# Order of the first loads and of one stretch of VectorE work in a residual LoRA layer

### What is the reference?

```python
result = jnp.einsum('bsd,od->bso', x, base_weight) + base_bias
A = lora_A_w[adapter_ids]
Bw = lora_B_w[adapter_ids]
h = jnp.einsum('bsd,brd->bsr', x, A)
lora_out = jnp.einsum('bsr,bor->bso', h, Bw)
x = x + (result + lora_out)
```

### What was edited?

The loads of panel 4 move from ScalarE's queue to SyncE's, which now issues, in this order: the first tile of x, panels 4 and 5, the second tile of x, the adapter numbers, the bias, panels 6 and 7 as single panels (before as one group of two), then the other two groups. GpSimd adds the identity to the first two panels ahead of its four steps on the adapter numbers. The split of the bias moves back in ScalarE's and VectorE's lists. At the end of the plain pairs, VectorE's list has both halves of `t3` and `split_h(2, 0)` ahead of the sums of x blocks for pair 3.

```diff
@@ SyncE
             load_x(0, 0, True)
+            load_w_panel(sp, PANEL_ORDER[0])
+            load_w_panel(sp, PANEL_ORDER[1])
+            load_x(0, 1, True)
             sp.dma_start(ids_in[:, :], ids.rearrange("(a n) -> a n", a=1)).then_inc(ids_landed, 16)
             sp.dma_start(bias_in[:, :], bias.rearrange("(p k) -> p k", p=P)).then_inc(bias_landed, 16)
-            load_w_panel(sp, PANEL_ORDER[1])
-            load_x(0, 1, True)
-            for g in range(1, NW // 2):
+            for n in range(2, WBUFS):
+                load_w_panel(sp, PANEL_ORDER[n])
+            for g in range(2, NW // 2):
                 load_w(sp, GROUP_ORDER[g])
@@ GpSimd
+            add_panel(0)
+            add_panel(1)
             pool.wait_ge(ids_landed, 16)
             nc.gpsimd.tensor_copy(ids_f[:, :], ids_in[:, :]).then_inc(ids_step, 1)
...
             pool.wait_ge(ids_step, 4)
-            for n in range(2):
-                pool.wait_ge(w_landed[PANEL_ORDER[n]], 16 * NQ)
-                add_identity(n)
-            for g in range(1, NW // 2):
+            add_panel(2)
+            add_panel(3)
+            for g in range(2, NW // 2):
                 pool.wait_ge(w_landed[2 * GROUP_ORDER[g]], 16 * NQ)
@@ ScalarE
-            load_w_panel(act, PANEL_ORDER[0])
...
-            act.wait_ge(bias_landed, 16)
-            nc.scalar.copy(bias_parts[:, 0, :], bias_in[:, :]).then_inc(bias_split, 1)
             high_x(0, 0, 0, False)
             high_w(0)
             high_w(1)
             high_x(0, 0, 1, False)
+            act.wait_ge(bias_landed, 16)
+            nc.scalar.copy(bias_parts[:, 0, :], bias_in[:, :]).then_inc(bias_split, 1)
@@ VectorE
             low_w(0)
             low_w(1)
-            dve.wait_ge(bias_split, 1)
-            nc.vector.tensor_tensor(bias_parts[:, 1, :], bias_in[:, :], bias_parts[:, 0, :].bitcast(F32),
-                                    ALU.subtract).then_inc(bias_split, 1)
             turn_x(0, 1, True)
             turn_w(2)
             low_x(0, 0, 1, True)
             turn_w(3)
+            dve.wait_ge(bias_split, 1)
+            nc.vector.tensor_tensor(bias_parts[:, 1, :], bias_in[:, :], bias_parts[:, 0, :].bitcast(F32),
+                                    ALU.subtract).then_inc(bias_split, 1)
@@ VectorE, end of the plain pairs
             turn_x(3, 0)
             turn_x(3, 1)
+            third_table(0)
+            third_table(1)
+            split_h(2, 0)
             sums(3, 1, False)
-            third_table(0)
-            split_h(2, 0)
-            third_table(1)
+            keep_own(2, 0, prod[0][0:3 * Q, 0:P])
             split_h(2, 1)
-            keep_own(2, 0, prod[0][0:3 * Q, 0:P])
             turn_b(3, 0)
```

More of the change, by code:

```diff
@@ L404, in _, with add_identity, add_panel @@
             pool.wait_ge(own_ready, 2)
+            def add_identity(n):
+                i = PANEL_ORDER[n]
+                q, c = P * i // DQ, P * i % DQ
+                for k in range(XB):
+                    diagonal = w_raw[Q * q:Q * q + Q, i, k, c + Q * k:c + Q * k + Q]
+                    nc.gpsimd.tensor_tensor(diagonal, diagonal, ident32[Q * q:Q * q + Q, :],
+                                            ALU.add).then_inc(w_plus_i, 1)
+            def add_panel(n):
+                pool.wait_ge(w_landed[PANEL_ORDER[n]], 16 * NQ)
+                add_identity(n)
+            add_panel(0)
+            add_panel(1)
             pool.wait_ge(ids_landed, 16)
```

### Where does the old version spend its time?

How to read it: one execution, slowest core, us unless ns; L and a number is a source line. 1 busy time by engine, 2 the same in 40 slices (tenths; PEclk the granted TensorE clock), 3 DMA queues, 4 the chain that set the end, 5 groups by cost and what they waited for, 6 DMA issues and landing times.

```text
span 746.1 us, 14010 instructions
## 1 busy us (share of the span) xinstructions
PE 721.7 (97%) x4216; PEld 644.3 (86%) x4216; DVE 570.9 (77%) x1141; ACT 168.0 (23%) x345; POOL 157.1 (21%) x110
## 2 busy tenths in 40 slices
PE   0999899999999999999999999999999999999997
PEld 0989898889988889988888888889888888888886
DVE  4997898777788777788777788777788777778852
ACT  3433132211222221222221222221222221122210
POOL 3400132211222212122212122212122221122210
PEclk9999999999999999999999999999999999999999
DMA  9866667655766555767555767655667655666431
GB/s 197 173 182 191 199 183 212 200 165 150 188 191 197 174 163 146 200 174 199 183 165 151 188 172 199 188 166 158 171 175 201 195 163 163 157 182 198 141 127 57
DMA packets 123940, 130.32 MB, mean 175 GB/s; under 512 B 13329, under 2 KB 107538, under 8 KB 123922
## 3 DMA queue, kind: packets, MB, share of 16 engines
q1 hardware_dynamic: 123346, 129.57, 62.5%
q10 hardware_dynamic: 576, 0.52, 0.3%
HBM read 79.70 MB, written 50.33 MB: 174 GB/s over the span
## 4 chain that ended last, share of the span: by engine, by line
PE 93%; DVE 3%; DMA 1%; SPq 1%; issue 1%; ACT 1%; POOL 0%; DVEq 0%; ACTq 0%
PE prod L583 30%; PE right L583 24%; PE main L583 20%; PE edge L583 18%; DMA w_raw<-in_L_cond_base_weight 1%; PE prod L588 1%; DVE x_turned L784 1%; SPq L253 0%; DVE s L808 0%; DVE t L908 0%; DVE w_turned L869 0%; DVE t L879 0%; DVE b_turned L834 0%; DVE t L903 0%; ACT xh L467 0%
## 5 line engine op out<-in xcount | busy, mean ns | idle before, releaser
L583 PE MATMUL right<-wh,xh 128*128 128x512 f32 (+1 forms) x512 | 199.2, 394 | 17.2 <-DVE t L879 17.2
L583 PE MATMUL prod<-t,s 128*128 128x512 f32 x696 | 162.6, 389 | 0.0
L448 POOL TENSOR_TENSOR s<-xl,s 128x1024 fp32r<-128x1024 f32 x29 | 70.8, 2442 | 400.7 <-PE right L583 389.7
L583 PEld LDWEIGHTS prod<-t,s 128*128 128x128 f32 x696 | 130.6, 188 | 27.3 <-DVE res L1010 0.2
L583 PE MATMUL main<-wh,xh 128*128 128x288 f32 (+1 forms) x512 | 144.5, 296 | 0.0
L583 PE MATMUL edge<-wh,xh 128*128 128x288 f32 (+1 forms) x512 | 144.3, 295 | 0.0
L583 PEld LDWEIGHTS right<-wh,xh 128*128 128x128 f32 x512 | 96.9, 189 | 18.3 <-DVE t L879 17.4
L583 PEld LDWEIGHTS edge<-wh,xh 128*128 128x128 f32 x512 | 94.3, 188 | 20.4
L439 POOL TENSOR_TENSOR s<-xh 128x1024 fp32r<-128x1024 f32 x29 | 71.0, 2450 | 147.4 <-PE prod L583 94.0
L583 PEld LDWEIGHTS main<-wh,xh 128*128 128x128 f32 x512 | 94.2, 190 | 0.0
L487 ACT COPY h_low<-edge 128x32 f32<-128x32 f32 x64 | 11.9, 186 | 341.3 <-PE edge L583 341.3
(11 more groups left out here) (91 smaller groups left out, 1036.9 us busy)
## 6 DMA issues: line engine op xcount, KB each, us to landing
x_raw<-in_x SPq DMA_DIRECT2D x256, 128.0 KB, 3.3
out<-res SPq DMA_DIRECT2D x64, 512.0 KB, 3.0
b_moving<-b_bounce SPq DMA_DIRECT2D x192, 128.0 KB, 3.1
b_bounce<-b_split SPq DMA_DIRECT2D x64, 256.0 KB, 2.3
a_raw<-in_L_cond_lora_A_w SPq DMA_DIRECT2D x128, 64.0 KB
b_raw<-in_L_cond_lora_B_w SPq DMA_DIRECT2D x128, 64.0 KB, 1.8
w_raw<-in_L_cond_base_weight SPq DMA_DIRECT2D x12, 256.0 KB, 10.8
w_raw<-in_L_cond_base_weight ACTq DMA_DIRECT2D x4, 128.0 KB, 5.0
```

The lines of the kernel that those rows point to most:

```text
L448: nc.gpsimd.tensor_tensor(s4[:, :, :], xl[:, 0].bitcast(F32), s2[:, :, :].bitcast(F32), ALU.subtract).then_inc(s4_ready, 1)
L583: return nc.tensor.matmul(bank, stationary, moving, start=first, stop=last, skip_group_check=True)
```

### How long did it take before?

| | |
|---|---|
| median of 3 runs | 747.05 us |
| profiled execution | 747.87 us |
| its span in the trace | 746.1 us |
| PE (TensorE matmul) busy | 721.7 us, 97% |
| DVE (VectorE) busy | 570.9 us, 77% |
| POOL (GpSimd) busy | 157.1 us, 21% |
| ACT (ScalarE) busy | 168.0 us, 23% |
| PE waiting for `t` of line 879 (low weight parts), up to 160 us | 17.2 us in 2 waits, longest 16.8 us |
| PE waiting for `h_split`, up to 160 us | 2.3 us in 1 wait |
| TensorE clock granted, mean | 0.996 |

### What was expected?

TensorE, busy for 97% of the span, was taken as the bound, so only its waits could be won. 747.05 - 1.5 - 2.0 gave about 743.6 us, range 741.9 to 745.6.

### What happened to the run time?

Run time stayed within half a per cent, down by 0.39%.

The changed kernel took 744.58 us (median of 7 runs, 744.32 to 745.51); the kernel before, run beside it, took 747.58 us (7 runs, 746.97 to 748.18). The ratio is 0.9961, with a 95% interval of 0.9951 to 0.9971: about 2.9 us faster. The profiled execution took 744.53 us and its span is 742.8 us, against 747.87 and 746.1 us.

The account below looks back on a forecast made before the run.

Parts of the forecast that it names:

- the start: Before TensorE's first matmul: identity added first shrinks VectorE's 1.62 us wait, TensorE starts about 1.6 us earlier; 1.5 us kept.
- the stretch ahead of pair 3: End of the plain pairs: sums moved behind third weight sum and split of h; 2.0 us gained in all.
- Panel 6 sooner keeps the lead: Panels after the first two: loaded singly, panel 6 comes sooner than 17.78 us, though adapter numbers may hold its add.
- The wait for the split of h: TensorE, end of the plain pairs: the 2.32 us wait shrinks by 1.0 to 1.3 us rather than vanishing.
- The clock: Two groups of 8 matmuls after that wait, 2.05 and 1.77 us against 1.12: part of 1.6 us may come back.
- What VectorE takes back: After the shorter wait TensorE meets VectorE's next additions with little room, so only 2.0 us in all is counted.
- The way to a slower kernel: All on one queue: first panels land later, adapter loads issued some 2 us later; 748.6 us, chance 0.04.

Follow-up runs that it names:

- the early part alone: Changed kernel with VectorE's list at the end of the plain pairs put back as before; 746.53 against 748.14 us for the kernel before, ratio 0.9978.
- the late part alone: Kernel before with only the third weight sum and the split of h moved ahead of the sums of x blocks; 746.64 against 748.14 us, ratio 0.9981.

### Why was the prediction nearly right?

Forecast were 743.6 us and a gain of 3.5 us, in two terms: 1.5 us from the start and 2.0 us from the stretch ahead of pair 3. Measured were 744.58 us and a gain of 2.9 us, with an interval of 2.2 to 3.7 us (ratios 0.9951 to 0.9971 of 747.58 us), which holds the 3.5. Main cause of the measured outcome: TensorE, busy for 97% of the span with the same work, waits less in two places, at the start (16.85 us, now 15.58, and 0.38 us behind it, now none) and ahead of pair 3 (2.32 us, now 1.02), and each gives about half of the gain. With the early part alone the kernel took 746.53 us against 748.14 (1.6 us, ratio 0.9978, 0.9969 to 0.9987), with the late part alone 746.64 (1.4 us, ratio 0.9981, 0.9972 to 0.9990).

**The start: right in size, half wrong in its way.** The forecast had the add of the identity, moved ahead of the adapter numbers, shrink VectorE's wait of 1.62 us and so start TensorE 1.6 us sooner. TensorE started 1.27 us sooner (16.85 to 15.58 us), but that wait grew to 2.07 us. VectorE turned the first tile of x at 5.34 instead of 8.09 us and then waited for panel 4, which it turned 2.29 us sooner (10.95 to 8.66 us). The move of the identity by itself is worth nothing that can be measured: alone it gave 747.77 against 748.14 us, ratio 0.9995 (0.9986 to 1.0004). VectorE's wait ahead of panel 4 was gone there and panel 4 was turned 1.37 us sooner, but the step from there to TensorE failed: VectorE then stood 0.77 us for panel 5, which GpSimd got only at 11.03 us, and TensorE began 0.35 us sooner. With x landing at 8.21 us and panels 6 and 7 together as before, panel 6 was turned at 19.15 us. With the rest of the change and the two queues of before TensorE began 0.58 us sooner. So more than half of the 1.27 us at the first matmul came with the order of the loads on one queue, which the forecast did not count; that the size came out so near is in part luck.

**Panel 6 sooner keeps the lead: right.** In the whole change VectorE had the low parts of panels 6 and 7 at 22.89 us, 24.56 before, and TensorE did not stand for them. With the two panels grouped again the first matmul stayed at 15.58 us, but panel 6 was turned at 18.20 instead of 17.03 us, the low parts were ready at 24.07 us, and the lead of 1.36 us fell to 0.47. With the two queues of before and single panels the lead was still 0.98 us. Those are single traces; the two times, 745.42 and 745.25 us (ratios 0.9970 and 0.9968), are too near to the whole change's 0.9961 to rank the parts by time. The adapter numbers did hold panel 6 back, as the forecast feared, by 0.35 us of VectorE's time.

**The wait for the split of h: right.** Forecast was a fall of 1.0 to 1.3 us, because GpSimd's difference of two x blocks would hold the third weight sum, now first in VectorE's list, as it had held VectorE's second sum of x blocks (3.30 us). The wait fell by 1.30 us, from 2.32 to 1.02. The two halves of the third weight sum took 6.66 us; with GpSimd's difference moved behind them they took 4.45 us and the wait was gone.

The Trainium skill, page "SBUF — State Buffer", section "Who interferes with whom", says that a VectorE instruction with two inputs in SBUF contends with a GpSimd instruction that reads SBUF, and that the order of issue decides which of the two blocks. The trace agrees: the first half, under way when GpSimd's difference began at 79.33 us, took 2.25 us, as without overlap; the difference took 3.27 against 2.42 us, and the second half, behind it, 4.49 against 2.28 us.

**The clock: right in direction, its size not settled.** Forecast was that a shorter wait may give back part of 1.6 us of slow matmuls. From the turn of h of pair 2's first tile to that of its second TensorE took 4.48 us before and 3.13 us after, 1.35 us less. Behind 2.32 us of idling the granted clock was 0.54 to 0.61 for some 4 us, mostly its lower level of 1.2 GHz; behind 1.02 us it was 1.00, 2.4 GHz. That is one execution of each. Of 27 executions of the kernel before, 18 have a mean clock of 0.996 or 0.997 and 7 of 0.999 or 1.0, and the 18 took only 0.4 us more in the mean (748.25 against 747.81 us); with the early part alone, where the wait of 2.32 us is back, 6 of 11 took 0.8 us more than the other 5 (746.89 against 746.09 us). So 1.35 us is what the clock cost in the profiled execution; how much of it is in the median is not shown.

**What VectorE takes back: right in kind, a little short in size.** Forecast were up to 1.3 us of waiting and part of 1.6 us of slow matmuls, less what TensorE loses at VectorE's next additions: 2.0 us in all. In the profiled executions 1.30 and 1.35 us made 2.65, and the room ran out: a new wait of 0.43 us, and 0.68 us of the lead lost around it, so 1.9 us of the late part were left in the trace at the last turn of h. Timed alone the late part gave 1.4 us; its interval, 0.7 to 2.1 us (ratios 0.9972 to 0.9990 of 748.14 us), holds 2.0. The sum of 3.5 us was 0.6 us too large by the ratio, and that lies inside the interval, so it is not shown that a term was off; the late one is the likelier, since not every execution of the kernel before had lost the clock. The forecast's median for the kernel before was 747.05 us and that measured beside the changed one 747.58, which is the rest of the distance to 744.58.

**The way to a slower kernel did not come.** The forecast's risk was that on one queue the first panels land later. They did not: GpSimd, waiting for nothing but the landing, began on panel 4 at 7.76 us and on panel 5 at 9.98 us, with the loads as before and the identity first at 8.68 and 11.03 us. The adapter loads were issued 0.6 us later (18.72 against 18.15 us), not 2, and VectorE turned A at 28.36 us without a wait. In the early part's profiled execution, the longest of its 11, VectorE waited 0.65 us for A, so the risk was real and small.

### What carries over to other kernels?

Where several engines hand a first operand on, the start is the latest of several landings and of every step between: moving one step alone may gain nothing (0.9995 here), so follow the next operand too. A wait of TensorE can cost more than its length when the clock falls behind it (in the profiled execution 2.32 us of idling and about 1.35 us of slow matmuls), but look at the clock of all executions before counting on it: here 7 of 27 had not lost it. Long two-input work of VectorE that overlapped with GpSimd's lost about as much time as GpSimd's took (2.2 us), and changing its place in VectorE's list only moved the hold; holding GpSimd's work back removed it, but no gain in time was shown from that (ratio 0.9952 against 0.9961, inside the interval), and TensorE waited 0.54 and 0.50 us for later steps of VectorE.

### What did the runs show of the hardware that was not expected?

GpSimd's work got in between two VectorE instructions that stood one behind the other in VectorE's list, and the second one paid. In the changed kernel GpSimd's difference began at 79.33 us, while VectorE's first half of the third weight sum was under way from 78.09 us; that half took 2.25 us, as alone. The second half took 4.49 us instead of 2.28, and the difference ended at 82.60 us (79.33 + 3.27). From the timeline of VectorE after, 82 to 83 us:

```profile
80.26 4.49 DVE L910 SCALAR_TENSOR_TENSOR t<-wh,t 128x2048 fp32r<-128x2048 f32 x1
```

In the kernel before it was the same with the two sums of x blocks: the first took 1.23 us, the second 3.30, with GpSimd's difference of 3.44 us begun at 80.69 us, beside the first. That VectorE stood still until GpSimd was done is read from these times; no row shows it.

GpSimd's steps on the 128 adapter numbers, on one partition, are slowed as well: the last two took 0.45 and 0.64 us before, and 1.46 and 1.50 us after, when VectorE's subtractions ran beside them (two of them, 2.58 us together from 12.95 us). From the timeline of GpSimd before:

```profile
8.79 0.45 POOL L411 TENSOR_TENSOR ids_f<-ids_f,ids_neg 1x128 f32<-1x128 f32 x1
9.33 0.64 POOL L413 TENSOR_SCALAR ids_ok<-ids_f 1x128 int32<-1x128 f32 x1
```

One profile can mislead by a whole effect: the execution that was profiled for the early part alone took 748.07 us, where the median of that kernel is 746.53. Panel 4 came 0.9 us later than in the changed kernel with the same instructions ahead of it; the clock behind the wait of 2.32 us was at 0.50; and one load of B held TensorE for 0.29 us. How the 1.5 us divide among these is not shown.
